# Three buffers of down pairs and three of head weights in the first stage of a three-block layer

## What was changed

The head weights (`kcq`, `wqr`, `wq`) have a ring of three in place of four, so head h + 3 is loaded once the fold of head h is out, where head h + 4 was. The ring `w` of down pairs has three buffers in place of two, so pair n + 3 is asked for when pair n has been read, where pair n + 2 was. VectorE's loop over the 12 pairs, six turns of two with a register in its waits, is written out, with constants. The ring `q` keeps two buffers. The four parts of `first.load` are issued after the same stores as before.

```diff
--- before.py
+++ after.py
@@ -350,13 +350,13 @@
         rows = sb(st, "rows", [P, 4, D])
         x, hn = rows[:, 0:2, :], rows[:, 2:4, :]
         hq_t = big[:, 0:DT, :]
-        kcq = sb(st, "kcq", [P, 4, QT, K])
-        wqr = sb(st, "wqr", [P, 4, QT, R])
-        wq = sb(st, "wq", [P, 4, D])
+        kcq = sb(st, "kcq", [P, 3, QT, K])
+        wqr = sb(st, "wqr", [P, 3, QT, R])
+        wq = sb(st, "wq", [P, 3, D])
         m_sb = sb(st, "m_sb", [P, 2, R])
         fold = big[:, DT:2 * DT, :]
         qr = sb(st, "qr", [P, 2, N])
-        w = sb(st, "w", [P, 2, 2, BLK, BLK])
+        w = sb(st, "w", [P, 3, 2, BLK, BLK])
         c = sb(st, "c", [P, 2, BLK, BLK], BF16)
         q = sb(st, "q", [P, 2, 2, BLK, BLK], BF16)
         most = sb(st, "most", [P, 2, BLK // 2, BLK], BF16)
@@ -381,15 +381,15 @@
         var_ready, sd_ready = sig("var_ready", ahead=2), sig("sd_ready")
         turned = sig("turned", ahead=4)
         turned_out = sig("turned_out", ahead=4)
-        head_in = [sig(f"head_in{v}", 48) for v in range(4)]
+        head_in = [sig(f"head_in{v}", 48) for v in range(3)]
         m_done, m_out = sig("m_done"), sig("m_out")
         fold_done = sig("fold_done")
         fold_out = sig("fold_out", ahead=2)
         query_done = sig("query_done")
         query_out = sig("query_out", ahead=4)
         query_stored = sig("query_stored", 16, 1)
-        w_in = [sig(f"w_in{u}", 16) for u in range(2)]
-        w_free = sig("w_free", ahead=2)
+        w_in = [sig(f"w_in{u}", 16) for u in range(3)]
+        w_free = sig("w_free", ahead=3)
         q_ready = sig("q_ready")
         q_stored = [sig(f"q_stored{u}", 16, 1) for u in range(2)]
         raw_in = [sig(f"raw_in{v}", 16) for v in range(4)]
@@ -417,9 +417,10 @@
                         sp.wait_ge(hn_ready.sem, hn_ready.at(2 * i + u - 1))
                         sp.dma_start(x[:, u, :], x_v[2 * i + u]).then_inc(x_in[u].sem, 16)
 
-                def load(n, v):
-
-                    sp.wait_ge(w_free.sem, w_free.at(n - 1))
+                def load(n):
+
+                    v = n % 3
+                    sp.wait_ge(w_free.sem, w_free.at(n - 2))
                     sp.dma_start(w[:, v, :, :, :], a["down"][bass.ds(2 * n, 2)]
                                  .rearrange("m p j o -> p m j o")).then_inc(w_in[v].sem, 16)
 
@@ -429,15 +430,14 @@
                                  q[:, v, :, :, :].rearrange("p m j o -> p m (j o)"))\
                         .then_inc(q_stored[v].sem, 16)
 
-                for n in range(2):
-                    load(n, n)
-                for n in range(2, PAIRS):
-                    load(n, n % 2)
-                    store(n - 2, n % 2)
-                    if n >= 5 and n - 5 < 4:
-                        first.load(sp, a, n - 5)
-                for n in range(PAIRS - 2, PAIRS):
+                for n in range(3):
+                    load(n)
+                for n in range(PAIRS):
+                    if n + 3 < PAIRS:
+                        load(n + 3)
                     store(n, n % 2)
+                    if 3 <= n < 7:
+                        first.load(sp, a, n - 3)
                 sp.wait_ge(end_made.sem, END_ROPED)
                 sp.dma_start(end_d, first.end_kr[:, 0, :]).then_inc(end_made.sem, 16)
                 sp.wait_ge(query_stored.sem, query_stored.at(DT))
@@ -502,12 +502,12 @@
                 base = NT // 2 * per
                 order.start(base)
 
-                def pair(i, v):
-
-                    n = 2 * i + v
-
-                    dve.wait_ge(w_in[v].sem, w_in[v].at(i + 1))
-                    magnitudes(dve, w[:, v, :, :, :].rearrange("p m j o -> p (m j) o"),
+                def pair(n):
+
+                    b, v = n % 3, n % 2
+
+                    dve.wait_ge(w_in[b].sem, w_in[b].at(n // 3 + 1))
+                    magnitudes(dve, w[:, b, :, :, :].rearrange("p m j o -> p (m j) o"),
                                c[:, :, :, :].rearrange("p m j o -> p (m j) o"))\
                         .then_inc(order.sem, order.one())
                     dve.wait_ge(order.sem, order.so_far())
@@ -519,13 +519,13 @@
                                       in1=over_middle(low_e[:, :, :], BLK), op=ALU.max)\
                         .then_inc(order.sem, order.one())
                     dve.wait_ge(order.sem, order.so_far())
-                    dve.scalar_tensor_tensor(out=w[:, v, :, :, :], in0=c[:, :, :, :], scalar=W_SHIFT,
-                                             in1=w[:, v, :, :, :], op0=ALU.mult, op1=ALU.add)\
+                    dve.scalar_tensor_tensor(out=w[:, b, :, :, :], in0=c[:, :, :, :], scalar=W_SHIFT,
+                                             in1=w[:, b, :, :, :], op0=ALU.mult, op1=ALU.add)\
                         .then_inc(order.sem, order.one())
                     dve.wait_ge(order.sem, order.so_far())
-                    dve.wait_ge(q_stored[v].sem, q_stored[v].at(i))
+                    dve.wait_ge(q_stored[v].sem, q_stored[v].at(n // 2))
                     dve.scalar_tensor_tensor(out=q[:, v, :, :, :], in0=c[:, :, :, :], scalar=-W_SHIFT,
-                                             in1=w[:, v, :, :, :], op0=ALU.mult, op1=ALU.add)\
+                                             in1=w[:, b, :, :, :], op0=ALU.mult, op1=ALU.add)\
                         .then_inc(w_free.sem, 1)
                     dve.wait_ge(w_free.sem, w_free.at(n + 1))
                     dve.tensor_tensor(out=q[:, v, :, :, :], in0=q[:, v, :, :, :],
@@ -536,13 +536,8 @@
                                       in1=over_middle(low[:, :, :], BLK), op=ALU.max)\
                         .then_inc(q_ready.sem, 1)
 
-                base, per = order.so_far(), 2 * (1 + 5 + 4 + 1 + 1 + 1)
-                with dve.Fori(0, PAIRS // 2) as i:
-                    order.start(base + i * per)
-                    for v in range(2):
-                        pair(i, v)
-                    order.counted(per)
-                order.start(base + PAIRS // 2 * per)
+                for n in range(PAIRS):
+                    pair(n)
                 dve.wait_ge(abs_done.sem, abs_done.at(4 * DT))
                 dve.tensor_reduce(out=wsums[:, :], in_=wabs[:, :].rearrange("p (m t) -> p m t", m=4),
                                   axis=AX.X, op=ALU.add).then_inc(consts.sem, 1)
@@ -611,13 +606,13 @@
                         act.activation(fold[:, :, h * R:(h + 1) * R],
                                        banks[6 + u][:, :].rearrange("p (c r) -> p c r", c=DT),
                                        ACT.Copy).then_inc(fold_out.sem, 1)
-                        if h + 4 < H:
-                            load_head(act, h % 4, h + 4)
+                        if h + 3 < H:
+                            load_head(act, h % 3, h + 3)
 
                 for i in range(NT // 2):
                     transposed(i)
                     if i == 0:
-                        for v in range(4):
+                        for v in range(3):
                             load_head(act, v, v)
                     if i in (1, 2):
                         small_out(i - 1)
@@ -661,12 +656,12 @@
                 def small(pair):
                     for u in range(2):
                         h = 2 * pair + u
-                        pe.wait_ge(head_in[h % 4].sem, head_in[h % 4].at(h // 4 + 1))
+                        pe.wait_ge(head_in[h % 3].sem, head_in[h % 3].at(h // 3 + 1))
 
                         pe.wait_ge(m_out.sem, m_out.at(max(h - 1, 0)))
                         for j in range(QT):
-                            ins = pe.matmul(banks[4 + u][:, 0:R], kcq[:, h % 4, j, :],
-                                            wqr[:, h % 4, j, :], start=j == 0, stop=j == QT - 1)
+                            ins = pe.matmul(banks[4 + u][:, 0:R], kcq[:, h % 3, j, :],
+                                            wqr[:, h % 3, j, :], start=j == 0, stop=j == QT - 1)
                         ins.then_inc(m_done.sem, 1)
 
                 def folding(pair):
@@ -677,7 +672,7 @@
                         pe.wait_ge(fold_out.sem, fold_out.at(h - 1))
                         for j in range(DT):
                             ins = pe.matmul(banks[6 + u][:, j * R:(j + 1) * R],
-                                            wq[:, h % 4, j * P:(j + 1) * P], m_sb[:, u, :],
+                                            wq[:, h % 3, j * P:(j + 1) * P], m_sb[:, u, :],
                                             start=True, stop=True)
                         ins.then_inc(fold_done.sem, 1)
```

## What the kernel has to compute

```python
# cross attention; hidden_q = layernorm(x)
q_hk  = (hidden_q @ Wq.T).reshape(b, s, H, K)             # H 16, K 128
q_big = jnp.einsum('bshk,hkq->bshq', q_hk, w_kc_q)        # 768 wide
q_r   = jnp.einsum('bshq,hqr->bhsr', q_big, W_qr)         # 64 wide
scores = jnp.einsum('bhsr,bhlr->bhsl', q_r, k_r)
...
# self attention: every weight is scaled by the mean of its magnitudes
scale = 1.0 / jnp.clip(jnp.mean(jnp.abs(w)), 1e-05)
w_q   = jnp.clip(jnp.round(w * scale), -1, 1) / scale
...
# feed forward: weights rounded in blocks of 32
amax = jnp.max(jnp.abs(xb), axis=-1, keepdims=True)
sexp = jnp.floor(jnp.log2(jnp.where(amax == 0, 1.0, amax))) - 2.0
q    = _quantize_elem(xb / 2**sexp, 2, 1.0, 6.0) * 2**sexp
inter = jax.nn.silu(gate) * up
return inter @ q(w_down).T
```

## Where the time went without the edit

| what | value |
|---|---|
| median of 3 runs | 1690.1 us (1687.82 to 1691.9) |
| the profiled execution, its own time | 1691.49 us |
| its span | 1689.7 us |
| TensorE matmul, busy share of the span | 83% |
| VectorE, busy share | 76% |
| ScalarE, busy share | 39% |
| granted TensorE clock, mean | 0.919 |
| DMA, mean over the span | 155 GB/s |

### Profiler output for the unedited kernel

One profiled execution on the slowest core, in us unless ns is written; L12 is line 12 of the kernel. 1 busy time (PEld: TensorE's weight loads), 2 busy tenths in 40 slices (PEclk: granted clock), 3 DMA queues, 4 the chain that ended last, 5 costly groups with the idle time before them and its releaser, 6 DMA issues. The chain is left out here.

```text
span 1689.7 us, 23822 instructions
## 1 busy us (share of the span) xinstructions
PE 1406.5 (83%) x6792; PEld 838.4 (50%) x6792; DVE 1283.0 (76%) x2303; ACT 660.6 (39%) x1302; POOL 120.1 (7%) x184
## 2 busy tenths in 40 slices
PE   5999768887887887859999957989837998896998
PEld 5766345565565564634444424555523443344554
DVE  5999589999999999933888882788755999996111
ACT  2333455666656666620222223555511222222000
POOL 1010000000000000000000000000001332232000
PEclk8999888998999998979999978999958999997999
DMA  8999554554554554554363552111116522200111
GB/s 300 337 404 412 185 170 158 166 196 145 178 199 142 180 198 140 183 222 169 125 226 147 197 201 75 50 39 62 37 52 229 180 99 80 106 0 25 50 62 62
DMA packets 113853, 261.50 MB, mean 155 GB/s; under 512 B 10448, under 2 KB 39024, under 8 KB 111120
## 3 DMA queue, kind: packets, MB, share of 16 engines
q1 hardware_dynamic: 89616, 186.48, 31.7%
q10 hardware_dynamic: 24192, 74.46, 11.7%
HBM read 195.66 MB, written 58.75 MB: 151 GB/s over the span
## 5 line engine op out<-in xcount | busy, mean ns | idle before, releaser
L2138 PE MATMUL psum<-gu,x 128*128 128x512 bf16 x1024 | 236.4, 396 | 34.3 <-DVE silu L2081 20.3
L1415 PE MATMUL psum<-big,lat 128*128 128x512 f32 x512 | 223.8, 598 | 16.3 <-DMA lat<-latent_d 16.3
L2138 PEld LDWEIGHTS psum<-gu,x 128*128 x1024 | 103.7, 101 | 166.8 <-issue 56.0
L1132 PE MATMUL psum<-at_t,kr 128*128 128x512 f32 x256 | 136.6, 683 | 43.2 <-ACT at_t L1017 43.2
L1415 PEld LDWEIGHTS psum<-big,lat 128*128 128x128 f32 x512 | 97.7, 192 | 137.2 <-issue 137.2
L1113 PE MATMUL psum<-kr_t,qs 128*128 128x257 f32 x512 | 117.6, 382 | 7.2 <-ACT qs L977 4.8
L2021 ACT ACTIVATE mid<-mq 128x512 bf16 (+1 forms) x64 | 40.3, 630 | 191.1 <-POOL mq L283 191.1
L693 PE MATMUL psum<-big 128*128 128x512 f32 x256 | 112.5, 595 | 0.0
L2167 PE MATMUL psum<-down,shared 128*128 128x512 bf16 x512 | 111.1, 379 | 0.2
L1113 PEld LDWEIGHTS psum<-kr_t,qs 128*128 128x128 f32 x512 | 95.4, 190 | 30.2 <-issue 12.3
L1132 PEld LDWEIGHTS psum<-at_t,kr 128*128 128x128 f32 x256 | 52.7, 216 | 108.2 <-issue 102.0
(11 more groups left out here) (186 smaller groups left out, 2546.7 us busy)
## 6 DMA issues: line engine op xcount, KB each, us to landing
w<-in_gate_up SPq DMA_DIRECT2D x18, 1024.0 KB, 5.6
rows<-in_bit_w ACTq DMA_DIRECT2D x32, 512.0 KB, 7.3
big<-in_gate_up SPq DMA_DIRECT2D x16, 1024.0 KB, 8.8
gate_up_q<-q SPq DMA_DIRECT2D x32, 512.0 KB, 3.4
raw<-in_bit_w ACTq DMA_DIRECT2D x32, 512.0 KB, 6.0
gu<-gate_up_q SPq DMA_DIRECT2D x16, 1024.0 KB, 6.6
w<-in_down SPq DMA_DIRECT2D x12, 1024.0 KB, 10.3
kv<-in_ctx SPq DMA_DIRECT2D x36, 256.0 KB, 3.4
```

The lines of the kernel that those rows point to most:

```text
L1132: ins = pe.matmul(banks[6 + cc][:, :], kr[:, u, j, cc * P:(cc + 1) * P], at_t[:, j, :], start=j == 0, stop=j == NC - 1)
L1415: ins = pe.matmul(banks[2 * u + hf], lat[:, u, h, :], wo[:, h, hf * 512:(hf + 1) * 512], start=h == 0, stop=h == H - 1)
L2138: ins = pe.matmul(banks[2 * s + half], x3[:, t, c, :], gu[:, v, half:2 * PPC:2, c * P:(c + 1) * P], start=c == 0, stop=c == JL - 1)
```

## Timing with the edit

Slower: a run takes 1.8% more time than it did.

The changed kernel takes 1719.76 us (median of 4 runs, 1712.22 to 1722.4) against 1688.96 us before: 30.8 us more, a ratio of 1.0175 with a 95% interval of 1.0136 to 1.0214. The profiled execution took 1722.4 us, its span is 1720.6 us.

What follows compares the result with a forecast made beforehand. The prediction took TensorE to bound the first stage; late odd heads, about 2 us in each of six turns, add 12 us, and at most about 1 us off the path goes: 1702 us, range 1690 to 1720.

Steps and rivals of the forecast that it cites:

- TensorE bounds the first stage: First stage: TensorE has no idle time from the second pair of heads on; largest item 256 query matmuls, 112.5 us.
- the down pairs are off the path: First stage, VectorE: third down buffer and written-out loop remove at most about 1 us, off the path.
- the odd heads come some 5 us late in each turn: First stage: wq lands at 116.2, wanted near 111.1, in each of six turns; 30 us at most by medians.
- one turn of about 20 us: First stage: before the change, the odd head's weights are asked for one whole turn of about 20 us ahead.
- The sixth turn: First stage: the lateness of some 5 us was counted in each of six turns, this one included.
- the discount from 5 to 2 us a turn: First stage: slower TensorE asks for less, landings shorten, so about 2 us a turn is taken, not some 5.
- The prediction's rival: Start: one head less queued brings x rows earlier, odd heads land within 7 us; 1688 us, chance 0.2 for within 0.2%.
- The forecast of 12 us: First stage: about 2 us a turn over six turns, 12 us, all on the path, nothing later gives it back.

## Review

### Why the prediction was right in direction and mechanism, and short in size

The main cause: with three head buffers the last of each odd head's weights is asked for about 7 us before TensorE needs it, while it takes about 12 us to land in full queues (a DMA share of about 1.0). The kernel before with only the head buffers cut to three took 1712.32 us against 1687.23 us, a ratio of 1.0161 (1.0129 to 1.0193), where the whole change gave 1.0175 (1.0136 to 1.0214) and 1719.76 us.

- That TensorE bounds the first stage held. Its end moved by 34.3 us (the next stage's first load goes out at 238.75 us in place of 204.44), and that reached the end of the kernel as 30.9 us of span, within the scatter of what follows.
- That the down pairs are off the path held: VectorE's 0.6 us of wait for them went to 0.0 and bought nothing. That their third buffer might cost something was not in the prediction. With the pairs asked for as late as before, the changed kernel took 1714.59 us, 1.0135 (1.0111 to 1.0158), which doesn't settle it; TensorE's waits for wq still summed to 19.6 us, in seven places in place of five.
- That the odd heads come some 5 us late in each turn (the work on one pair of heads) held in the main. The prediction put their lead before the change at one turn of about 20 us; it was 25.6 us (wq issued at 105.65, wanted at about 131.2), which its sum doesn't use. In the five turns that waited, TensorE stood for 5.59, 2.48, 5.39, 4.21 and 4.08 us, 21.7 us in all. The sixth turn, which the prediction counted too, shows no wait; its loads went out when the queues were no longer full (a DMA share of 0.65 in 160 to 180 us, 1.03 in the 20 us before).
- The step that failed is the discount from 5 to 2 us a turn, on the ground that a slower TensorE asks for less and landings shorten. The five waits were 4.3 us on average. A slower TensorE did ask for less: from 60 to 165 us ScalarE's queue moved 18.23 MB in place of 21.88, and from 60 to 100 us the DMA share was 0.79, where it had been 0.94 and 1.02. But from 100 to 160 us, where three of the waits lie, it was 1.02 to 1.04, as before. SyncE's queue moved 20.29 MB (19.61 before): its down pairs follow VectorE, which keeps its step of about 12 us a pair, and the next stage's inputs come between them. And the landings hardly shortened: wq landed after 11.8 us at the median where it was 11.9, and the odd head's wq let the waiting matmuls go on 9.2, 12.4, 11.3 and 11.0 us after its issue in the second to fifth turns.
- A term was missing: the clock. In the 2 us after a wait the granted clock was at 0.50 (0.61 after the shortest one), and the same matmuls took 32.4 us for the small products (24.8 before) and 120.8 us for the query halves (112.5 before): 7.6 + 8.3 = 15.9 us, about three quarters as much as the waits. In the five turns themselves it was 14.9 us, so some 3 us a turn were to be priced beside the wait. When useless matmuls filled the whole wait, the small products and the query half went back to 1.45 and 7.08 us, from 2.82 and 8.55. With half that filler, filler and remaining waits made 25.1 us, more than the 21.7 us of waits in the changed kernel, and yet the stage was 8.8 us shorter. In the total the gain is not clear of the noise: 1715.0 us, 1.0153 (1.0132 to 1.0175), against 1.0175 (1.0136 to 1.0214).
- The prediction's rival said that one head less in the queue at the start brings the x rows earlier, and that the odd heads land in time. They did not land in time. The first turn of the query halves did begin earlier, at 46.85 us in place of 49.81, but not by the x rows: VectorE finished the last of them at 45.68 us in place of 44.39. The second pair's small products and folds took 3.01 and 3.74 us at a granted clock of 1.00, where they had taken 5.22 and 7.04 us at 0.50. That pair ran so slowly in the profiled executions of both kernels with four head buffers and in none of the six with three; how the buffers bring that about stays open.
- The sum as it should have been: 21.7 + 15.9 - 3.0 = 34.6 us, where 34.3 us of stage were measured. The forecast of 12 us was well under half of the 30.8 us measured. That the range of 1690 to 1720 us holds the median of 1719.76 is luck: two of the four executions, 1721.96 and 1722.4, were above 1720.
- That it needs full queues is shown by taking traffic away: without 28 of the 32 loads of self-attention weights (14.7 MB) the changed kernel took 1692.65 us, 1.0030 (1.0009 to 1.0052), and wq landed after 8.3 us at the median; four head buffers without the same loads gave 0.9999 (0.9985 to 1.0014).

### What to carry to other kernels

The lead of a load is the time between what frees its buffer and what needs it; where turns work on buffers in pairs, going from four to three doesn't take a quarter of it, but here all but 7 of 26 us for one of the two. Compare the lead with the landing time in that very stretch of the trace, here 12 us at a DMA share of 1.0. And price a wait of TensorE by the wait plus the slow matmuls after it; don't discount it by traffic that another engine paces.

### What was not expected of the hardware

How short an idle time costs the clock. In the run with three head buffers alone, TensorE stood 0.22 us in one turn and 2.25 us in the next:

```profile
69.04 1.55 PE L668 MATMUL psum<-wqr,kcq 128*128 128x64 f32 x12 [0.22 <-DMA wq<-in_wq]
70.43 7.09 PE L693 MATMUL psum<-big 128*128 128x512 f32 x16
...
91.49 2.18 PE L668 MATMUL psum<-wqr,kcq 128*128 128x64 f32 x12 [2.25 <-DMA wq<-in_wq]
93.46 8.17 PE L693 MATMUL psum<-big 128*128 128x512 f32 x16
```

After 0.22 us the query half took 7.09 us, after 2.25 us 8.17 us: a wait of 2.25 us cost about 1.1 us in the query half and 0.7 us in the small products on top. The same holds over all runs here: six waits of 2.07 to 2.50 us cost 1.8 to 3.5 us each in these two groups, and five of 0.20 to 0.81 us cost 0.1 us each.

The queues moved 404 to 427 GB/s in the windows of 2 to 11 us shown above at a DMA share above 1.0, reads from HBM for the most part. The Trainium skill, "DMA: Bandwidth & Descriptors", "Where 436 GB/s comes from", puts the ceiling of the fabric at 435 GB/s. These windows agree with it; single slices of 2.6 us in the view of 60 to 165 us read up to 449 GB/s, so slices that short don't test it. The same section gives about 358 GB/s as the HBM limit of a core, a stack's 716 GB/s shared by two. Here one core ran alone and held a mean of 396 GB/s over 105 us in the kernel before, so that share did not bind it.
